# A selective scan on one core: who sums the third token block of 30 states in a batch

### What is the reference?

```python
xc = silu(causal_conv(x))                    # 4 taps
dA = exp(dt[..., None] * A)                  # A < 0
dBx = dt[..., None] * B_t[:, None, :] * x_t[..., None]
h = dA * h + dBx                             # along the tokens
y = einsum('bdn,bn->bd', h, C_t)             # sum over the 16 states
y = (ys + D * xc) * silu(z)
```

### What does the change do?

Block 2 of the 30 states in THIRD_OFF (numbered 0 to 63 in a batch) is scaled by ScalarE and added by GpSimd, as block 3 is. y_part gets a second buffer, the two semaphores of this path become one for each block, and the counts follow from the list. State 32 is the first of its group, so ScalarE writes it into y_acc and GpSimd adds nothing.

```diff
+THIRD_OFF = (7, 8, 9, 18, 19, 22, 23, *range(26, 31), *range(32, 47), 53, 54, 55)
+
+def by_vector(S, tb):
+    return tb < 2 or S % 16 == 15 or (tb == 2 and S % STEPS not in THIRD_OFF)
...
-def by_vector(S, tb):
-
-    return tb < TB - 1 or S % 16 == 15
...
-        y_part = sb("y_part", [P, GT * P])
+        y_part = sb("y_part", [P, 2, GT * P])
...
+            def add_part(S, tb):
+
+                if S < 0 or S % 16 == 0 or by_vector(S, tb):
                     return
-                pool.wait_ge(part_scaled, scaled_count(S) + 1)
-                if S % 16 > 1:
-                    pool.wait_ge(part_added, pool_count(S - 1) + 1)
-                nc.gpsimd.tensor_tensor(y_acc[:, tb, :], y_acc[:, tb, :], y_part[:, :], ALU.add).then_inc(part_added, 1)
+                pool.wait_ge(part_scaled[tb], scaled_count(S, tb) + 1)
+                if by_vector(S - 1, tb):
+                    pool.wait_ge(stt_done, stt_count(S - 1, tb) + 1)
+                else:
+                    ge(pool, part_added[tb], pool_count(S, tb))
+                nc.gpsimd.tensor_tensor(y_acc[:, tb, :], y_acc[:, tb, :], y_part[:, tb - 2, :], ALU.add).then_inc(part_added[tb], 1)
...
-                        if i == 3:
-                            add_part(S - 2)
+                        if i >= 2:
+                            add_part(S - 2, i)
...
-                elif tb == 0:
-                    pe.wait_ge(stt_done, stt_count(S - 1, 2) + 1)
-                elif tb == 1:
-                    pe.wait_ge(part_scaled, scaled_count(S - 1) + 1)
+                elif tb >= 2:
+                    pe.wait_ge(stt_done, stt_count(S, tb - 2) + 1)
+                elif by_vector(S - 1, tb + 2):
+                    pe.wait_ge(stt_done, stt_count(S - 1, tb + 2) + 1)
                 else:
-                    pe.wait_ge(stt_done, stt_count(S, tb - 2) + 1)
+                    pe.wait_ge(part_scaled[tb + 2], scaled_count(S - 1, tb + 2) + 1)
...
-            def scale_part(S):
+            def scale_part(S, tb):
...
-                nc.scalar.activation(y_acc[:, tb, :] if n == 0 else y_part[:, :], hT_ps[:, tb % 2, :], ACT.Copy,
-                                     scale=c_now[:, tb, n:n + 1]).then_inc(part_scaled, 1)
+                nc.scalar.activation(y_acc[:, tb, :] if n == 0 else y_part[:, tb - 2, :], hT_ps[:, tb % 2, :], ACT.Copy,
+                                     scale=c_now[:, tb, n:n + 1]).then_inc(part_scaled[tb], 1)
...
-                    if i == 1 and 0 <= S - 2 < NB * STEPS and not by_vector(S - 2, TB - 1):
-                        scale_part(S - 2)
+                    if i < 2 and 0 <= S - 2 < NB * STEPS and not by_vector(S - 2, i + 2):
+                        scale_part(S - 2, i + 2)
```

More of the change, by code:

```diff
@@ L79, in dt_in_x, with scaled_count, added, pool_count @@
     return g == 1 or (g in (0, 3) and i % 2 == 1)
+THIRD_OFF = (7, 8, 9, 18, 19, 22, 23, *range(26, 31), *range(32, 47), 53, 54, 55)
+def by_vector(S, tb):
+    return tb < 2 or S % 16 == 15 or (tb == 2 and S % STEPS not in THIRD_OFF)
 def stt_count(S, tb):
[L86 to L96, removed]
-def by_vector(S, tb):
-    return tb < TB - 1 or S % 16 == 15
+    in_batch = sum(by_vector(n, k) for n in range(STEPS) for k in range(TB))
+    return (in_batch * (S // STEPS) + sum(by_vector(n, k) for n in range(S % STEPS) for k in range(TB))
+            + sum(by_vector(S, k) for k in range(tb)))
+def scaled_count(S, tb):
+    return sum(not by_vector(n, tb) for n in range(STEPS)) * (S // STEPS) + sum(not by_vector(n, tb) for n in range(S % STEPS))
+def added(S, tb):
+    return S % 16 > 0 and not by_vector(S, tb)
+def pool_count(S, tb):
+    return sum(added(n, tb) for n in range(STEPS)) * (S // STEPS) + sum(added(n, tb) for n in range(S % STEPS))
 def ge(eng, sem, value):
@@ L314, in build @@
         z_stored = [sem(f"z_stored{j}") for j in range(2)]
+        part_scaled = {tb: sem(f"part_scaled{tb}") for tb in (2, 3)}
+        part_added = {tb: sem(f"part_added{tb}") for tb in (2, 3)}
         low_loaded = [sem(f"low_loaded{j}") for j in range(TB)]
@@ L328, in build @@
         m_free, x_free, f_free, p_free = sem("m_free"), sem("x_free"), sem("f_free"), sem("p_free")
-        scan_done, stt_done, part_scaled, part_added, gate_done, routed, shifted, bc_done, c_copied, dt_done = (
-            sem(n) for n in ("scan_done", "stt_done", "part_scaled", "part_added", "gate_done", "routed", "shifted", "bc_done",
+        scan_done, stt_done, gate_done, routed, shifted, bc_done, c_copied, dt_done = (
+            sem(n) for n in ("scan_done", "stt_done", "gate_done", "routed", "shifted", "bc_done",
                              "c_copied", "dt_done"))
@@ L537, in delta @@
                     .then_inc(dtu_done, 1)
-            def add_part(S):
-                tb = TB - 1
-                if S < 0 or S % 16 in (0, 15):
+            def add_part(S, tb):
+                if S < 0 or S % 16 == 0 or by_vector(S, tb):
                     return
-                pool.wait_ge(part_scaled, scaled_count(S) + 1)
-                if S % 16 > 1:
-                    pool.wait_ge(part_added, pool_count(S - 1) + 1)
-                nc.gpsimd.tensor_tensor(y_acc[:, tb, :], y_acc[:, tb, :], y_part[:, :], ALU.add).then_inc(part_added, 1)
+                pool.wait_ge(part_scaled[tb], scaled_count(S, tb) + 1)
[4 more added lines that the diff above has]
+                nc.gpsimd.tensor_tensor(y_acc[:, tb, :], y_acc[:, tb, :], y_part[:, tb - 2, :], ALU.add).then_inc(part_added[tb], 1)
             steps_taken = [0]
@@ L597, in step @@
                 if it.behind and not it.scan and s < 2:
-                    add_part(S - 2)
+                    for tb in (2, 3):
+                        add_part(S - 2, tb)
                 if it.scan:
@@ L1027, in accumulate @@
                 else:
-                    if tb == TB - 1:
-                        dve.wait_ge(part_added, pool_count(S - 1) + 1)
+                    if by_vector(S - 1, tb):
+                        dve.wait_ge(stt_done, stt_count(S - 1, tb) + 1)
+                    elif n == 1:
+                        dve.wait_ge(part_scaled[tb], scaled_count(S - 1, tb) + 1)
                     else:
-                        dve.wait_ge(stt_done, stt_count(S - 1, tb) + 1)
+                        dve.wait_ge(part_added[tb], pool_count(S - 1, tb) + 1)
                     nc.vector.scalar_tensor_tensor(out=y_acc[:, tb, :], in0=hT_ps[:, tb % 2, :],
@@ L1339, in z_silu @@
                               z_st[:, q % 2, :, :]).then_inc(z_stored[q % 2], 16)
-            def scale_part(S):
-                tb, b, n = TB - 1, S // STEPS, S % 16
+            def scale_part(S, tb):
+                b, n = S // STEPS, S % 16
                 if n == 0:
@@ L1347, in scale_part @@
                 else:
-                    ge(act, part_added, pool_count(S - 1) + 1)
+                    ge(act, part_added[tb], pool_count(S, tb))
                 act.wait_ge(hT_ready, 4 * S + tb + 1)
-                nc.scalar.activation(y_acc[:, tb, :] if n == 0 else y_part[:, :], hT_ps[:, tb % 2, :], ACT.Copy,
-                                     scale=c_now[:, tb, n:n + 1]).then_inc(part_scaled, 1)
+                nc.scalar.activation(y_acc[:, tb, :] if n == 0 else y_part[:, tb - 2, :], hT_ps[:, tb % 2, :], ACT.Copy,
+                                     scale=c_now[:, tb, n:n + 1]).then_inc(part_scaled[tb], 1)
             def low_copied(ba, half):
```

### What did one profiled run look like?

How to read it: one execution, slowest core, us unless ns; L and a number is a source line. 1 busy time by engine, 2 the same in 40 slices (tenths; PEclk the granted TensorE clock), 3 DMA queues, 4 the chain that set the end, 5 groups by cost and what they waited for, 6 DMA issues and landing times. The chain is left out here.

```text
span 4783.9 us, 52921 instructions
## 1 busy us (share of the span) xinstructions
PE 3851.9 (81%) x15905; PEld 2208.8 (46%) x15905; DVE 4050.0 (85%) x4832; ACT 2638.5 (55%) x3902; POOL 3489.3 (73%) x2980
## 2 busy tenths in 40 slices
PE   8777667888788878788878878888787888878898
PEld 4344444444444544444444444445444444444444
DVE  2488998999889988899889998899898998999920
ACT  2456655665556655666556655566555655565500
POOL 0387788877887778877778777877788778888810
PEclk9878858999899989999899998999899998999999
DMA  4343334454444545454445544445354544445444
GB/s 167 103 134 115 95 101 130 150 186 142 135 157 145 167 133 165 157 160 149 134 139 160 185 141 140 155 146 175 118 170 148 174 132 151 152 151 171 132 159 151
DMA packets 368175, 702.74 MB, mean 147 GB/s; under 512 B 32290, under 2 KB 138930, under 8 KB 367763
## 3 DMA queue, kind: packets, MB, share of 16 engines
q1 hardware_dynamic: 226160, 434.79, 28.0%
q10 hardware_dynamic: 140194, 260.37, 17.3%
q0 software_dynamic: 1536, 4.20, 0.3%
HBM read 573.13 MB, written 126.10 MB: 146 GB/s over the span
## 5 line engine op out<-in xcount | busy, mean ns | idle before, releaser
L607 POOL TENSOR_TENSOR dBx<-u_sb,b_row 128x512 f32<-128x512 f32 x2048 | 2564.2, 1274 | 536.3 <-DVE h_sb L1211 489.6
L1211 DVE TENSOR_TENSOR_SCAN h_sb<-dA_ps,dBx 128x512 f32<-128x512 f32 x2048 | 2449.6, 1210 | 190.0 <-ACT dA_ps L1527 165.9
L1527 ACT ACTIVATE dA_ps<-dt_sb,a_sb 128x512 f32<-128x512 f32 x2048 | 1406.4, 689 | 1250.0 <-DVE h_sb L1211 1226.9
L721 PE MATMUL hT_ps<-ident,h_sb 128*128 128x128 f32 x8192 | 1355.9, 294 | 650.5 <-DVE h_sb L1211 433.5
L721 PEld LDWEIGHTS hT_ps<-ident,h_sb 128*128 128x128 f32 x8192 | 1037.9, 152 | 1686.8 <-DVE h_sb L1211 738.8
L1032 DVE SCALAR_TENSOR_TENSOR y_acc<-hT_ps,c_now,y_acc 128x512 f32<-128x512 f32 x1472 | 1073.9, 730 | 137.7 <-PE hT_ps L721 131.3
L772 PE MATMUL f_ps<-w_ring,y_ring 128*128 128x512 f32 x2048 | 1065.3, 613 | 0.0
L547 POOL TENSOR_TENSOR y_acc<-y_acc,y_part 128x512 f32<-128x512 f32 x448 | 569.9, 1272 | 329.0 <-ACT y_part L1350 309.6
L806 PE MATMUL f_ps<-w_ring,h2nT 128*128 128x512 f32 x1024 | 539.7, 619 | 24.4 <-DVE res L1084 24.4
L871 PE MATMUL m_ps<-lowT,m_ring 128*128 128x512 f32 x704 | 381.4, 669 | 79.7 <-DVE cz L1098 56.4
L772 PEld LDWEIGHTS f_ps<-w_ring,y_ring 128*128 128x128 f32 x2048 | 330.8, 197 | 61.2 <-issue 61.2
(11 more groups left out here) (162 smaller groups left out, 2934.0 us busy)
## 6 DMA issues: line engine op xcount, KB each, us to landing
b_row<-b_rows ACTq DMA_DIRECT2D x512, 256.0 KB, 3.6
w_ring<-w_o SPq DMA_DIRECT2D x256, 512.0 KB, 4.4
y_ring<-y_spill SPq DMA_DIRECT2D x256, 256.0 KB, 4.7
w_ring<-w_f SPq DMA_DIRECT2D x128, 512.0 KB, 4.2
m_ring<-m_in SPq DMA_DIRECT2D x256, 128.0 KB, 3.6
xc_spill<-cz ACTq DMA_DIRECT2D x64, 512.0 KB, 3.1
u_sb<-xc_spill SPq DMA_DIRECT2D x32, 1024.0 KB, 7.4
silu_z_spill<-z_st ACTq DMA_DIRECT2D x64, 512.0 KB, 3.2
```

The source lines that it names most:

```text
L607: nc.gpsimd.tensor_tensor(dBx[:, i, :], u_sb[:, g % 2, i, :], b_row[:, s % 4, :], ALU.mult) \
L721: mm = nc.tensor.transpose(hT_ps[:, tb % 2, i * P:(i + 1) * P], h_sb[:, s % 2, i, tb * P:(tb + 1) * P], ident[:, :])
L1211: nc.vector.tensor_tensor_scan(h_sb[:, s % 2, i, :], dA_ps[:, i % 2, :], dBx[:, i, :], 0.0, ALU.mult, ALU.add).then_inc(scan_done, 1)
L1527: nc.scalar.activation(dA_ps[:, i % 2, :], dt_sb[:, g % 2, i, :], ACT.Exp, scale=a_sb[:, 4 * g + i, n:n + 1]).then_inc(exp_done, 1)
```

### How fast was the old version?

| | |
|---|---|
| median of three runs | 4770.26 us |
| profiled execution, its own time | 4785.71 us |
| its span in the trace | 4783.9 us |
| VectorE busy | 4050.0 us (85%) |
| TensorE busy | 3851.9 us (81%) |
| GpSimd busy | 3489.3 us (73%) |
| ScalarE busy | 2638.5 us (55%) |
| granted TensorE clock, mean | 0.922 |

### Did it help?

The kernel needs nearly the same time, 0.49% more.

The changed kernel took 4791.85 us (median of 17 runs, 4781.35 to 4802.09) against 4769.73 us before (17 runs): a ratio of 1.0049, 95% interval 1.0039 to 1.0059. It is 22 us slower; 100 us faster was forecast.

A forecast was written before the change was run, and what follows sets the result against it. The prediction took VectorE to bound the kernel where most of the change acts. Seven batches gaining 12 and 3 us each gave 105 us, the last lost about 5: 100 us less, 4670 us, range 4605 to 4740 us.

The forecast's parts named there:

- VectorE bounds the kernel where most of the change acts: In the convolution stretch VectorE was the limit, busy 68.03 of 70 us and 139.84 of 150 us.
- The gain of 0.6 us a state: Beside the convolution and what follows it, each moved sum of 0.73 us was to save 0.6 us.
- twenty states of a batch: States 26 to 30 and 32 to 46, beside the convolution and what follows it, were to gain 12 us a batch.
- The term for the other ten states: Ten states beside short work, with GpSimd 81% busy near the batch's end: perhaps 0.3 us each, 3 us a batch gained.
- ScalarE stays far from full: ScalarE was to take 240 added scalings of about 673 ns, 161 us in all, and keep idle time.
- The way to a slower kernel that the prediction named: Scaling queued before exponentials, awaiting a transpose: scans wait 0.9 us more in 240 steps, 216 against 175 us; 4811 us, slower's chance 0.06.
- GpSimd as the limit of the last batch: In the last batch, with no next batch to prepare and no convolution, GpSimd was to cost about 5 us.
- 7.0 us for a step without side work: In steps without side work, VectorE's four scans and three sums were to take 7.0 us, against GpSimd's 7.6 us.

### Why was the prediction wrong?

It forecast 4670 us; 4791.85 us were measured, slower than before.

The main cause: for 17 of the 30 states, the ones not beside the convolution, the sum left VectorE in steps where VectorE was not what held the next scan. Moved alone, these 17 states made the kernel 74 us slower (4845.68 us), while the 13 states beside the convolution alone made it 31 us faster (4740.66 us). The scans' wait for ScalarE's exponentials shows where: 165.9 us before, 168.4 us with the 13 states, 307.1 us with the 17. A part of that is only the freed time: in step 8 the wait grew by 0.64 us, as the sum left, and the step kept its 9.23 us. The rest of the account is the queue: in the step that was followed, ScalarE's queue holds a softplus between two exponentials; the new scaling came behind that and ahead of the exponential that the next scan needs (0.61 us from softplus to scan before, 1.19 us after), and TensorE's next transposes waited for the same scaling to free their PSUM bank (over the whole kernel 48.4 us before, 121.3 us after). With the scaling one place earlier in the queue, ahead of the softplus, and with VectorE's squares kept clear of a collision with GpSimd, the same work took 4744.26 us, no less than the 13 states alone. That the 17 states bring no gain is thus shown; how much of their loss is the place in the queue is in part argued.

In the change itself, gain and loss nearly cancelled in the batches 2 to 7, and the last batch, where GpSimd's added sums set the step, lost 17.5 us.

Point by point:

- "VectorE bounds the kernel where most of the change acts" held for the 13 states: a typical step beside the convolution went from 8.66 to 8.00 us. It fell for the 17.
- The gain of 0.6 us a state was about right in size (0.66 us in nine of the 13 steps and 0.31 in four, 0.55 on average), but not for "twenty states of a batch": the states 41 to 46 act in the steps 42 to 47, most of which lie behind the convolution. There the softplus and the projection's statistics stand, and the steps 43 to 48 lost 4.1 us a batch. The 16 steps 27 to 42 gave 8.5 us, not 12.
- The term for the other ten states, 3 us gained a batch, had the wrong sign: outside the steps 27 to 48 the middle batches lost 3.8 us. So a middle batch gained 553.6 - 552.9 = 0.7 us where 15 were forecast, and the first lost 3.6.
- The step that failed is "ScalarE stays far from full". It put the added 161 us of scalings at no cost but for a rival with a small chance. ScalarE did stay at 58%, and the scalings cost time all the same: with the 17 states moved, leaving out most of ScalarE's scaling brought the kernel from 74 us slower than before to 44. A share of busy time says nothing of what a new instruction stands in front of; the timeline of a step with a softplus shows, already before the change, the scan idle for 1.19 us with the exponential as the last thing that it waits for.
- The way to a slower kernel that the prediction named, a scaling ahead of the exponentials in ScalarE's queue, is what happened, but in part of the steps: 140 us of added wait, not 216, against 136 us less that VectorE was busy, not 175.
- GpSimd as the limit of the last batch was foreseen, but mis-sized: 17.5 us lost, not 5. The prediction added up the lengths of VectorE's instructions to 7.0 us for a step without side work; it took 6.44 us, as the next instruction starts 1.13 us after the start of a scan and 0.64 us after that of a sum, and so GpSimd's longer step cost more than the forecast had. Each step from 36 to 40 there took 7.36 us instead of 6.44; with GpSimd's addition halved it took 6.82, and the last batch was back at 485.9 us.

What stays open: how the loss splits between the exponential and the bank (putting the scaling behind the exponential shifted it from one to the other and cost some 27 us more); how much of it is the place in the queue and how much the added time of the two engines (with most of GpSimd's addition left out the 17 states cost 53 us, with most of ScalarE's scaling left out 44, and no kernel left out both); and how far the two groups of states, -31 and +74 us alone but +22 us together, truly differ from their sum, which the noise hardly allows to tell.

### What carries over to other kernels?

Before handing work to an engine with idle time, find in each kind of step what releases the next piece of the critical engine: an instruction given to a half-idle engine can cost its full time, and more, if it stands in an in-order queue between a late input and the result that others wait for. A buffer that the moved work frees belongs to the move: here TensorE's transposes waited on it. A freed engine that waits longer has lost nothing by that wait, and gained nothing either: compare the length of the step. Split a change by the stretches that it acts in and time them apart; a small total hid +74 and -31 us.

### What did the runs show of the hardware?

In these runs a VectorE product of two SBUF operands stood still for as long as GpSimd issued without a gap. With the new scaling moved ahead of the softplus, five of the eight squares of the projection (128x388 elements each) took 5.26 to 5.30 us, beside four GpSimd instructions in a row; in the change they took 1.11 us, where they got their turn after one, and 0.56 us with no GpSimd instruction beside them. With one operand in PSUM the same squares, made in two parts, took 0.42 and 0.29 us beside GpSimd. The scans, with one operand in PSUM, kept their 1210 ns beside a busier GpSimd. The Trainium skill, "SBUF — State Buffer", section "Who interferes with whom", states that a VectorE instruction with two SBUF inputs contends with a GpSimd instruction that reads SBUF; the trace agrees (5.28 us against 0.56 us). The Trainium skill, the same page, section "SBUF: two separate sides", also says that whichever of the two starts first gets the shared ports for the whole instruction; here VectorE waited beyond the one instruction that had started before it, over three more.
